# Turning split keys and queries with a transposing DMA instead of TensorE

### What does this kernel compute?

```python
# attention: 16 heads of 8; q and k of unit length
h = layernorm(x) * ln_w + ln_b
q, k, v = split(h @ qkv_w.T + qkv_b)          # per head
q = q / max(norm(q), 1e-12); k = k / max(norm(k), 1e-12)
attn = softmax((q @ k.T) * sqrt(8))
x1 = x + (attn @ v) @ out_w.T + out_b
# experts: 64 of 128 -> 512 -> 128, the best 3 of each token, at most 64 tokens each
top_l, top_i = top_k(x @ gate_w + gate_b, 3)
y = gelu(x[slots] @ w1[e] + b1[e]) @ w2[e] + b2[e]
out = x1 + sum(gates * y)
```

### Which lines change?

The transposes of the split queries of chunk 1 and of the split keys and queries of chunks 2 and 3, with the copies of their results, are taken out. In their place SyncE issues four transposing DMAs for each, from SBUF to SBUF, 128x512 float16 (128 KB) apiece: 20 in all. SyncE issues them ahead of the load of b1 and of the weights. Tiles 17, 25, 27 and 29 go back to the order of an ordinary tile.

```diff
--- before.py
+++ after.py
@@ -97,7 +97,9 @@
 
         return sum(1 for at in DOWN if at + 1 < n)
 
-    LATE = (9, 17, 22, 25, 27, 29, 30)
+    QUERIES_TURNED = 16 * CH
+    LATE_TURNED = 16 * CH * 2 * (NC - EARLY)
+    LATE = (9, 22, 30)
     MIXED = (88, 91, 101, 103, 109, 115, 121, 124, 126)
     PAIRED = LATE + MIXED + tuple(range(MOE_FROM, MOE_END)) + (MOE_END + 2, MOE_END + 3)
 
@@ -279,7 +281,7 @@
 
         names = """w_in c_in l1_in mw_in y_out const_ready xn_out base_done pool_chain dve_chain
             var_ready std_ready xn_ready hvar_ready hstd_ready hscale_ready hn_ready w1_in wt_ps wt_sb xnt_ps xnt_sb hnt_ps ht_sb qkv_ps qkv_sb v_ps v_sb lg_ps lg_sb
-            sq_ready nq_ready ns_ready inv_ready kn_ready qn_ready hi_k hi_q lo_k lo_q kt_ps qt_ps kt_sb qt_sb late_in late_sq late_std late_split late_ps late_sb
+            sq_ready nq_ready ns_ready inv_ready kn_ready qn_ready hi_k hi_q lo_k lo_q kt_ps qt_ps kt_sb qt_sb late_in late_sq late_std late_split queries_turned late_turned
             qk_ready exp_done av_done a_evac ep_ps ep_used top_ready gexp_ready mask_ready count_ready slots_ready
             ranked inverted slot_ready b1_in b1_ps b1_sb b2_in bt_ps bt_sb up_done h_sb gelu_done htr_ps htr_sb down_done y_sb
             ot_ps ot_sb x1_ps x1_sb xn2_ready xn2t_ps xn2t_sb lg2_ps l8_ready p8_exp g_ready
@@ -346,9 +348,22 @@
                     sp.dma_start(ring_b2[CAP * e:CAP * e + CAP], b2_d[first:first + 2 * RING - 1:2].partition_broadcast(CAP)
                                  ).then_inc(s["b2_in"], 16)
 
+            def turn_by_dma(dst, src, done):
+
+                cols = src.rearrange("p (t n) w d -> p t (n w d)", t=CH)
+                for t in range(CH):
+                    sp.dma_start_transpose(dst[:, :, P * t:P * t + P], cols[:, t, :]).then_inc(s[done], 16)
+
+            sp.wait_ge(s["hi_q"], EARLY)
+            sp.wait_ge(s["lo_q"], EARLY)
+            turn_by_dma(QT[:, :, BLK:2 * BLK], QSs[1], "queries_turned")
+            for i in range(2 * (NC - EARLY)):
+                c = EARLY + i // 2
+                sp.wait_ge(s["late_split"], i + 1)
+                turn_by_dma((QT if i % 2 else KT)[:, :, BLK * c:BLK * c + BLK], (late_q if i % 2 else late_k)[i // 2], "late_turned")
+
             sp.wait_ge(s["inverted"], 1)
             sp.wait_ge(s["base_done"], 2 * NC)
-            sp.wait_ge(s["late_split"], 2 * (NC - EARLY))
             sp.dma_start(b1_rows.rearrange("e c m -> e m c"), b1_d.rearrange("e (m c) -> e m c", c=HC0)).then_inc(s["b1_in"], 16)
             for i in range(RING):
                 load_up(i, i)
@@ -502,7 +517,7 @@
                     g.indirect_dma_start(YR[t // 6][:, t % 6, k, :], None, y2_out, bass.IndirectOffsetOnAxis(S2U[:, k, t:t + 1], 0),
                                          bounds_check=P * BLOCKS - 1, oob_is_err=True).then_inc(gathered[n % LANES], 16)
 
-            pool.wait_ge(s["late_sb"], 2 * (NC - EARLY))
+            pool.wait_ge(s["late_turned"], LATE_TURNED)
             g.iota(IOTA_R, [[1, P]], base=0, channel_multiplier=0, allow_small_or_imprecise_dtypes=True).then_inc(s["iota_ready"], 1)
             g.iota(THR[:], [[P, ST_TILES]], base=0, channel_multiplier=0, allow_small_or_imprecise_dtypes=True).then_inc(s["iota_ready"], 1)
             pool.wait_ge(s["y_out"], 16 * ROUNDS)
@@ -644,7 +659,7 @@
                         gelus(between)
                     act.wait_ge(s["qk_ready"], 2 * n + (h + 1))
                     if n == PBUF - 1 and h == 0:
-                        act.wait_ge(s["qt_ps"], EARLY)
+                        act.wait_ge(s["queries_turned"], QUERIES_TURNED)
                     if n >= PBUF and h == 0:
                         act.wait_ge(s["av_done"], n - (PBUF - 1))
                     a.activation(PR[:, n % PBUF, 2 * h:2 * h + 2, :], S[:, 2 * h:2 * h + 2, :], ACT.Exp, scale=SCALE
@@ -879,14 +894,6 @@
                 v.tensor_copy(KT[:, :, BLK * c:BLK * c + BLK], S[:, 0:2].rearrange("p b n -> p (b n)").bitcast(F16)
                               .rearrange("p (g n) -> p g n", g=NHG)).then_inc(s["kt_sb"], 1)
 
-            def next_queries():
-
-                dve.wait_ge(s["qt_ps"], 2)
-                dst = QT[:, :, BLK:2 * BLK]
-                for h in range(2):
-                    last = v.tensor_copy(dst[:, 2 * h:2 * h + 2, :], ps[5 + h][:].bitcast(F16).rearrange("p (g n) -> p g n", g=2))
-                last.then_inc(s["qt_sb"], 1)
-
             def unit_length(c):
 
                 dve.wait_ge(s["ns_ready"], c + 1)
@@ -940,14 +947,6 @@
                 link(v.tensor_copy(dst[:, :, hi, :], x2))
                 v.tensor_tensor(dst[:, :, lo, :], x2, dst[:, :, hi, :], ALU.subtract).then_inc(s["late_split"], 1)
 
-            def late_cols(i, c):
-
-                dve.wait_ge(s["late_ps"], i + 1)
-                dst = (QT if i % 2 else KT)[:, :, BLK * c:BLK * c + BLK]
-                for h in range(2):
-                    last = v.tensor_copy(dst[:, 2 * h:2 * h + 2, :], ps[5 + h][:].bitcast(F16).rearrange("p (g n) -> p g n", g=2))
-                last.then_inc(s["late_sb"], 1)
-
             def evacuate(g):
                 dve.wait_ge(s["av_done"], KT_TILES * (g + 1))
                 if g >= 2:
@@ -982,7 +981,6 @@
                 last = v.tensor_tensor(EQ[:, k], iota_e[:].unsqueeze(1).to_broadcast([P, NT, E0]),
                                        IXF[:, :, k:k + 1].to_broadcast([P, NT, E0]), ALU.is_equal)
             link(last)
-            next_queries()
             link(v.tensor_tensor(MH[:], EQ[:, 0], EQ[:, 1], ALU.add))
             link(v.tensor_tensor(MH[:], MH[:], EQ[:, 2], ALU.add))
 
@@ -1313,21 +1311,14 @@
                 if n == 16:
                     slot_hots()
                 if n == 18:
-                    late_cols(0, 2)
                     late_split(3, 1)
                     late_split(3, 0)
                 if n == 22:
                     slot_tokens()
-                if n == 25:
-                    late_cols(1, 2)
-                if n == 27:
-                    late_cols(2, 3)
-                if n == 29:
-                    late_cols(3, 3)
-                    dve.wait_ge(s["late_sb"], 4)
                 if n == 30:
                     shift_cols()
                 if n == 31:
+                    dve.wait_ge(s["late_turned"], LATE_TURNED)
                     moe_in(0)
                 if n - 1 in DOWN:
                     moe_y(DOWN[n - 1])
@@ -1544,33 +1535,6 @@
             turn_halves(KSs[1], 0, "kt_ps")
             warm(6, 16)
 
-            def next_queries():
-
-                pe.wait_ge(s["hi_q"], 2)
-                pe.wait_ge(s["lo_q"], 2)
-                pe.wait_ge(s["wt_sb"], 4)
-                cols = QSs[1].rearrange("p (t g j) w d -> p t g (j w d)", t=CH, g=NHG)
-                for g in range(NHG):
-                    dst = ps[5 + g // 2][:].bitcast(F16).rearrange("p (g t n) -> p g t n", g=2, t=CH)
-                    for t in range(CH):
-                        last = tr(dst[:, g % 2, t, :], cols[:, t, g, :], ident16[:])
-                last.then_inc(s["qt_ps"], 1)
-
-            def late_turn(i):
-
-                pe.wait_ge(s["late_split"], i + 1)
-                if i:
-                    pe.wait_ge(s["late_sb"], i)
-                    pe.wait_ge(s["slot_ready"], 1)
-                else:
-                    pe.wait_ge(s["ranked"], 1)
-                cols = (late_q if i % 2 else late_k)[i // 2].rearrange("p (t g j) w d -> p t g (j w d)", t=CH, g=NHG)
-                for g in range(NHG):
-                    dst = ps[5 + g // 2][:].bitcast(F16).rearrange("p (g t n) -> p g t n", g=2, t=CH)
-                    for t in range(CH):
-                        last = tr(dst[:, g % 2, t, :], cols[:, t, g, :], ident16[:])
-                last.then_inc(s["late_ps"], 1)
-
             def scores(n, h, first=False):
 
                 g, st = n // KT_TILES, n % KT_TILES
@@ -1659,7 +1623,6 @@
             def counts():
 
                 pe.wait_ge(s["mask_ready"], 1)
-                pe.wait_ge(s["qt_sb"], EARLY)
                 for h in range(2):
                     rows = slice(NT // 2 * h, NT // 2 * (h + 1))
                     mm(ps[5 + h][:], before[:], MH[:, rows, :].rearrange("p t e -> p (t e)"), start=True, stop=False)
@@ -1669,7 +1632,6 @@
             def invert():
 
                 pe.wait_ge(s["slots_ready"], 1)
-                pe.wait_ge(s["late_sb"], 1)
                 for k in range(TOPK):
                     for t in range(NT):
                         for odd in range(2):
@@ -1680,7 +1642,6 @@
             def shifts():
 
                 pe.wait_ge(s["b1_in"], 16)
-                pe.wait_ge(s["late_sb"], 2 * (NC - EARLY))
                 for c in range(HC0):
                     last = tr(ps[5][:, E0 * c:E0 * c + E0], b1_rows[:, c, :], ident[0:E0, 0:E0])
                 last.then_inc(s["b1_ps"], 1)
@@ -1845,20 +1806,14 @@
             pe.wait_ge(s["l1_in"], 32)
             for n in range(TILES):
```

(10 more changed lines are left out.)

### What did one profiled run look like?

The page is one execution under the profiler, slowest core; times in us unless marked ns, Lnnn a source line. Parts: engine busy times, 40 slices in busy tenths (PEclk is TensorE's granted clock), DMA queues, the critical chain, the costliest instruction groups (busy, mean ns, idle before and its releaser), DMA issues.

```text
span 494.1 us, 11548 instructions
## 1 busy us (share of the span) xinstructions
PE 446.2 (90%) x4532; PEld 241.3 (49%) x4532; DVE 300.8 (61%) x794; ACT 362.4 (73%) x486; POOL 170.3 (34%) x166
## 2 busy tenths in 40 slices
PE   6896999999999999999999899999979689989963
PEld 5884223343454644645545433333322278776653
DVE  6799988725334425334343012685669887979986
ACT  3867988876888797897888888988867356855511
POOL 4079000210330330320300046777600777403872
PEclk9998899999999999999999899999987899999997
DMA  5300000193478778797754176232200678921123
GB/s 157 88 1 1 1 2 1 46 310 100 134 202 294 246 256 255 227 318 233 208 198 167 48 221 204 52 72 72 70 1 2 208 212 232 243 82 34 42 70 86
DMA packets 52527, 66.66 MB, mean 135 GB/s; under 512 B 5165, under 2 KB 29386, under 8 KB 52474
## 3 DMA queue, kind: packets, MB, share of 16 engines
q1 hardware_dynamic: 47748, 56.88, 36.0%
q0 software_dynamic: 4320, 8.86, 9.0%
q10 hardware_dynamic: 406, 0.20, 0.1%
HBM read 56.81 MB, written 9.11 MB: 133 GB/s over the span
## 4 chain that ended last, share of the span: by engine, by line
PE 40%; ACT 17%; DVE 12%; issue 8%; DVEq 0%; ACTq 0%
PE bank L1597 12%; ACT region_b L650 9%; PE scores L1583 6%; PE bank L1643 4%; PE bank L1631 3%; ACT xn L656 2%; PE bank L1653 2%; PE bank L1917 2%; ACT L650 2%; ACT L656 2%; PE bank L1608 2%; ACT region_b L718 2%; PE scores L1905 1%; DVE region_a L1261 1%; PE bank L1722 1%
## 5 line engine op out<-in xcount | busy, mean ns | idle before, releaser
L650 ACT ACTIVATE region_b<-scores 128x1024 f32<-128x1024 f32 x256 | 242.9, 1041 | 59.0 <-PE scores L1583 58.8
L1597 PE MATMUL bank<-region_b 128*16 128x256 f32 x2048 | 150.2, 393 | 2.4 <-DVE av_out L955 2.4
L1583 PE MATMUL scores<-region_b 32*128 32x512 f16 x512 | 84.2, 391 | 12.6 <-ACT region_b L650 12.4
L475 POOL DMA_INDIRECT region_a<-xn_rows,slot_token x32 | 32.5, 1015 | 160.9 <-DVE h_rows L1048 108.2
L1597 PEld LDWEIGHTS bank<-region_b 128*16 128x16 f32 x2048 | 41.9, 96 | 60.9 <-issue 42.2
L1583 PEld LDWEIGHTS scores<-region_b 32*128 32x128 f16 x512 | 20.9, 91 | 90.0 <-ACT region_b L650 61.8
L494 POOL DMA_INDIRECT region_b<-xn_rows,slot_token x31 | 34.8, 1121 | 36.5 <-DVE slot_token L1214 27.4
L1048 DVE COPY h_rows<-bank 128x512 f32<-128x512 f32 x32 | 22.1, 692 | 24.7 <-PE bank L1631 24.7
L1064 DVE TENSOR_TENSOR slots_io<-bank,region_a 128x512 f32<-128x512 f32 x8 | 5.5, 692 | 51.7 <-PE bank L1653 51.7
L1631 PE MATMUL bank<-region_a,slots_io 128*64 128x512 f32 x128 | 32.8, 609 | 0.2
L1653 PE MATMUL bank<-region_a,xn 128*64 128x128 f32 x512 | 32.3, 280 | 0.5 <-issue 0.5
(11 more groups left out here) (277 smaller groups left out, 681.5 us busy)
## 6 DMA issues: line engine op xcount, KB each, us to landing
region_a<-in_L_ffn_w SPq DMA_DIRECT2D x64, 512.0 KB, 5.1
region_b<-w_both SPq DMA_DIRECT2D x31, 256.0 KB, 3.5
region_a<-in_L_ffn_b SPq DMA_DIRECT2D x17, 128.0 KB, 7.3
slot_out<-slots_io SPq DMA_DIRECT2D x8, 256.0 KB, 8.1
w_both<-region_a SPq DMA_DIRECT2D x2, 1024.0 KB, 6.7
y_out<-region_b SPq DMA_DIRECT2D x7, 256.0 KB, 2.4
region_a<-in_L_attn_x SPq DMA_DIRECT2D x4, 256.0 KB, 4.3
xn_rows<-xn SPq DMA_DIRECT2D x1, 1024.0 KB, 5.1
```

The source lines that it names most:

```text
L475: g.indirect_dma_start(ring_in[m % RING], None, xn_rows, bass.IndirectOffsetOnAxis(IDX[:, m:m + 1], 0), bounds_check=T - 1, oob_is_err=Tru ...
L650: a.activation(PR[:, n % PBUF, 2 * h:2 * h + 2, :], S[:, 2 * h:2 * h + 2, :], ACT.Exp, scale=SCALE).then_inc(s["exp_done"], 1)
L1583: last = mm(S[:, j], KT[head, hg, keys], QT[head, hg, BLK * c:BLK * c + BLK], start=True, stop=True)
L1597: last = mm(AV[32 * j:32 * j + VW, cols], VA[:, tile, HG * (g % NHG) + j, :], PR[:, st % PBUF, j, cols], start=(st == 0 and half == 0), st ...
```

### What were the times without the change?

| | |
|---|---|
| median of 3 runs | 497.79 us (497.49 to 499.16) |
| span of the profiled execution | 494.1 us |
| TensorE busy | 446.2 us (90%) |
| ScalarE busy | 362.4 us (73%) |
| VectorE busy | 300.8 us (61%) |
| GpSimd busy | 170.3 us (34%) |
| chain that ended last | TensorE 40%, ScalarE 17%, VectorE 12%, issue 8% |
| granted TensorE clock, 44 to 50 us | 0.59 |
| granted TensorE clock, 58 to 113 us | 1.00 |
| DMA busy share, 50 to 92 us / 98 to 113 us | 0.01 / 0.97 to 1.0 |

### Faster or slower?

Change in run time: -0.61%.

The changed kernel took 495.39 us (median of 8 runs, 492.28 to 495.81) against 497.75 us (median of 8, 493.77 to 499.16): ratio 0.9939, 95% interval 0.9912 to 0.9965, so it is faster by 0.6%. The profiled executions have spans of 494.1 us before and 490.6 us after, 3.5 us apart; the one profiled of the changed kernel was the shortest of its eight (492.28 us). Executions of one kernel differ by some microseconds here, so a stage is better compared in the traces than by the medians.

The account below looks back on a forecast made before the run. ScalarE's exponentials were taken to set the pace in tiles 0 to 31; batches gave 1.2 + 4 x 1.07 = 5.5 us, limited by b1 to 2.3 to 5.5, taken as 3.8: 494.0 us, range 490.5 to 515.

Parts of the forecast that it names:

- ScalarE sets the pace, and a batch is worth nearly its length: Tiles 0 to 31 of attention: exponentials busy 59.8 of 69 us; removing four TensorE transpose batches saves about 1.07 us each.
- The batch behind tile 0, of the queries of chunk 1, is worth 1.2 us: Early attention: removing 16 TensorE transposes, 1.89 us at a low clock, was counted as 1.2 us saved.
- The load of b1, which the shift transposes read, limits the saving: Shift transposes at 112.44 us: b1's issue moves earlier only some 2.3 us, so the saving is 2.3 to 5.5 us.
- A group of four DMAs takes 2.5 us, at the rate of the 1024 KB store: Added transposing DMAs: 512 KB per group, priced from a store taking 5.1 us; late groups finish before 98 us.
- The limit that the prediction gave, some 8 us a group: Transposing DMAs in attention: each group of four must stay under some 8 us for the change to win.
- The strongest way to the other side: DMA queue: groups take 16 us, ending near 128 us, delaying b1 and expert weights; about +35 us, 533 us; slower 0.34.
- Behind tile 31 the gain is kept: After attention tile 31, TensorE leads the chain, so the time saved earlier remains.

### Why was the prediction right, and where it was off?

The main cause of the gain: the four late batches of 16 TensorE transposes, which stood between score matmuls that ScalarE was waiting for, are gone. With all the transposing DMAs in place, the old order of the tiles, and four idle batches of the same length put back on TensorE, the kernel took 498.46 us; the same kernel without the idle batches took 495.27 us. That is 3.2 us, as in the traces of the kernels before and after (3.3 us less of gaps on ScalarE).

- **Forecast of faster, 494.0 us in a range of 490.5 to 515: right.** The measured time is 495.39 us, a saving of 2.4 us where 3.8 was forecast. That it came so near is partly luck: the batches were put at 5.5 us where the gaps gave back 3.3, and 1.7 us were taken off for a wait that never came, so two errors cancelled in part.
- **ScalarE sets the pace, and a batch is worth nearly its length: right for the late batches.** Each was put at 1.07 us, 4.3 us in all. The gaps shrank by 3.3 us. A batch of 1.07 us made gaps that shrank by 0.89 to 0.96 us. For the first two, TensorE's starts show why: its matmuls overlap those next to them, so it took 0.99 us from start to start, and without it the transposes ahead of it took 0.10 us more. And when the last one went, the gap at the next tile grew from 0.20 to 0.58 us. The order in which the tiles' matmuls are issued had no share: with the old order alone the kernel took 495.27 us.
- **The batch behind tile 0, of the queries of chunk 1, is worth 1.2 us: wrong.** That is about ScalarE's gap in front of its sixth exponential, 1.23 us. With the batch gone the gap did not go; it moved two exponentials on (1.25 us at 50.96 us), where ScalarE waited for the first score matmuls behind the 16 value matmuls of tile 0; these took 1.91 us at a granted clock of 0.50 in both kernels. ScalarE came out of tile 9's gap at the same time, 67.8 us. Turning only these queries by DMA made the kernel 498.87 us, about 1.2 us slower than before (ratio 1.0033, 1.0009 to 1.0057), and turning all but these took 494.9 us. So this part of the change brings nothing and probably costs a little; by which way is open, since the run meant to tell (these queries by DMA and an idle batch in the old place: 498.59 us, ratio 0.9985 to 1.0062) was too wide.
- **The load of b1, which the shift transposes read, limits the saving, for it leaves only at the inversion of the slots, about 98 us: wrong.** It left at 94.71 us in the kernel before, 17.7 us ahead of its reader at 112.44 us. In the changed kernel it left 8.3 us later (103.03 us), took 2.6 us and still landed about 3.3 us ahead of its reader at 108.95 us. The prediction cut 5.5 us to 3.8 for a wait that never came; since the batches were worth 3.3 and not 5.5 us, the cut came out near the truth for a wrong reason.
- **A group of four DMAs takes 2.5 us, at the rate of the 1024 KB store: wrong, by more than two.** It takes 5.4 to 6.2 us of SyncE's time. The limit that the prediction gave, some 8 us a group, was reached from late groups that start about 64 us and run on. They did not: each waited for VectorE's split, and the third of the four began only at 90.92 us. An estimate from there, with b1 landing in 2.6 us and read at 108.95 us, leaves 7.7 us for each of the last two groups, so the limit came out near the truth, by luck. The Trainium skill, "VectorE: DVE Perf Modes", section "The three transpose paths", gives 1309 ns for a 128x128 transpose in 2-byte elements by DMA; here one of 128x512 held SyncE for 1.27 us and landed 2.5 us after its issue, so four times the elements held SyncE for about the page's time and landed in about twice that. "Advanced Engine Details and Errata" of the Trainium skill, section "X-Bar Transpose (TRN2)", expects 350 to 400 GB/s; back to back these go at 128 KB per 1.31 us, 100 GB/s, and the measurement decides. The DMA engines were busy for only 0.49 of the stretch from 42 to 46 us, in which SyncE issued them without a pause, so SyncE's issuing set that pace and not the transfers.
- **The strongest way to the other side is SyncE's queue, in which b1 and the weights stand behind the transposes: the mechanism is real and was close.** With one more group of four ahead of b1, started when the others had landed, b1 left 7.4 us later, TensorE waited 2.85 us for it, and the kernel took 499.81 us, slower than the one before the change. Of the 7.4 us, 2.6 are the wait for the landing, which a group simply queued would not have. The changed kernel had 3.3 us to spare, somewhat over half a group.
- **Behind tile 31 the gain is kept: right.** The tile pair at 112.34 us is 3.5 us earlier than before, and so is the end. The first weights leave 8.3 us later, and the profile shows no engine waiting for weights.

The medians differ by 2.4 us and the profiled executions by 3.5 us; that lies within the spread of the executions (the interval of the ratio is 1.7 to 4.4 us, and the execution profiled of the changed kernel was the shortest of its eight); what the early part costs may be in it.

### What carries over to other kernels?

Work taken off TensorE paid here only where ScalarE, which led, was seen waiting behind it, and by the part of the wait that goes; look at each batch's own gap, and ask what stands next in line, for it may make the same gap one step later. A transposing DMA was a good way out for such batches here and is worth trying if there is idle time in the queue: price it at 1.3 us of the issuing engine for 128x512 float16, one after another (one in each group of four took longer here, 1.5 to 2.3 us), and count what stands behind it in the same program order. If only some of the pieces have a gap to close, move only those.

### What was not expected of the hardware?

- A transposing DMA of 128x512 float16 from SBUF to SBUF held SyncE for 1.27 us, where a plain load of 512 KB held it for 0.53 us (2.12 us for four). Twenty of them added 10,880 packets to the profile (52,527 to 63,407) and 2.62 MB, 544 packets each. The view of the instructions of that line in the changed kernel (ns min/median/max, first and last start):

```profile
L355 SPq DMA_TRANSPOSE region_b<-region_b x4: 1252/1267/1507, 40.8 to 45.0; - x4
...
DMA to landing us min/median/max: 2.5/2.5/2.6
```

- TensorE's clock around tile 0 differs between executions of kernels whose TensorE work is the same up to there: 1.00 from 42 to 54 us in two profiled executions and as low as 0.50 in others. Where it was 1.00, ScalarE began its first 23 exponentials with no gap worth a line and came out of tile 9's gap at 65.6 and 66.5 us instead of 67.8 us, so 1.3 to 2.2 us earlier: as much as the whole early part of the change was expected to bring, or more. Both of these kernels had a batch of transposes behind tile 0; but so had the kernel before, at 0.50 from 46 to 50 us, so it isn't shown that the batch lifts the clock.
- A wait of 2.85 us on TensorE, in a stretch that began at a granted clock of 1.00, was followed by a stretch at 0.50, in which the same work took another 1.4 us (one execution, of the kernel with one more group ahead of b1).
